# Running the expert stage after the mixer stage, on tokens sorted by expert

### Which function is being tuned?

```python
mod = (_silu(L0_c) @ L0_wmod).reshape(L0_c.shape[0], 6, 1, -1)      # sa, ca, ga, sb, cb, gb
...
y = y @ out_proj_w.T + u                  # y: gated long convolution, u: the modulated norm of x
zm = rmsnorm(y, post_norm_w)
mlp = gelu(zm @ l1_w.T) * (zm @ l2_w.T) @ l3_w.T        # 128 -> 336 -> 128
x = x + ga * (y + mlp)
h = _layernorm(x) * (1 + cb) + sb
top1 = argmax(softmax(h @ gate_w.T))                    # 2 experts
masked = xf[None] * one_hot.T[:, :, None]
hid = relu(einsum("end,edh->enh", masked, w1) + b1)     # 128 -> 512, each expert on its own tokens
expert = einsum("enh,ehd->end", hid, w2) + b2
shared = relu(h @ sw1 + sb1) @ sw2 + sb2                # 128 -> 512 -> 128, all tokens
x = x + gb * (expert.sum(0) + shared)
```

### Which lines change?

The one loop becomes two. The mixer loop (a pipeline over steps with lags 0 to 4) computes the new x and the norm h, and finds the expert by multiplying h by the difference of the gate rows and summing on VectorE. A small product with a triangular matrix of ones counts the tokens in front, which gives each token its place: expert 1 from the front, expert 0 from the back. GpSimd scatters a row of 385 numbers for each token (h, new x, gb, token number) to DRAM. The gain ga is multiplied into the projection's weights by GpSimd (l3g), and x is added by a TensorE product with the identity. The expert loop reads the rows of 512 sorted tokens, in 17 steps: the two experts' sides are tiled from their own ends, and one step may repeat rows of which it writes only its own. In each step the shared expert and one routed expert are computed, 8 chunks up and 8 down; the routed expert's weights are copied from one SBUF tile to another by DMA, chosen by a register. The results are scattered to the output's rows by GpSimd, unwanted rows to spare rows behind it. The contribution of the other expert's biases to a token is added as a constant column.

The core of the diff (lines that were removed are left out; the removed loop is `step3` above):

```diff
+    raw_w = 2 * ff + 3 * hidden
+    split_w = 2 * ff + 2 * hidden
+    EXPERT = 2 * hidden + HC
+    MOD = 6
     RING = 4
+    STEPS = NG + 1
+    ROW = 3 * P + 1
+    FAR = 4 * TOK
+    ROW_SETS = 4
+    X1, GB, ID = P, 2 * P, 3 * P
...
+        def mixer(engine, step, first=4):
+
+            for s in range(first):
+                step(s, s % 4)
+            with engine.Fori(first // 4, NG // 4) as h:
+                for i in range(4):
+                    step(h * 4 + i, i, True)
+            for s in range(NG, NG + 4):
+                step(s, s % 4)
+
+        def experts(engine, step):
+
+            step(0, 0, False, True)
+            step(1, 1, True, True)
+            with engine.Fori(1, STEPS // 2) as h:
+                step(h * 2, 0, True, True)
+                step(h * 2 + 1, 1, True, True)
+            step(STEPS - 1, 0, True, False)
...
+        CHUNKS = 2 * HC
+        DVE_RELU = (3, 5)
...
+            def sorted_tile(t):
+                at = sp.value_load(tile_at[0:1, ds(t, 1)], min_val=0, max_val=TOK - GT)
+                return sorted_dram.ap()[ds(at, GT), :].rearrange("(j p) r -> p j r", p=P)
+
+            def load_h2(t, parity):
+                src = sorted_tile(t)
+                if not (isinstance(t, int) and t < 2):
+                    sp.wait_ge(S["trX"], t - 1)
+                sp.dma_start(h2_in[parity].rearrange("p (j c) -> p j c", c=P), src[:, :, 0:P]).then_inc(h2_sem[parity], 16)
+
+            def load_rest(t, parity):
+                src = sorted_tile(t)
+                if not (isinstance(t, int) and t < 2):
+                    sp.wait_ge(S["out_s"], t - 1)
+                sp.dma_start(rest_in[parity].rearrange("p (j r) -> p j r", r=ROW - P), src[:, :, P:]).then_inc(rest_sem[parity], 16)
+
+            def load_expert(t, of):
+                e = sp.value_load(other[0:1, ds(t, 1)], min_val=0, max_val=1)
+                if not (isinstance(t, int) and t == 0):
+                    if of:
+                        sp.wait_ge(S["ffoT_s"], t)
+                    else:
+                        sp.wait_ge(S["ffn_mm"], t * CHUNKS)
+                        sp.wait_ge(S["hid_hi_s"], t * CHUNKS)
+                sp.dma_start(pick[of][:, :].bitcast(F32), w_both[:, :].bitcast(F32)[:, ds(e * (2 * EXPERT) + of * EXPERT, EXPERT)]).then_inc(S["pick_down" if of else "pick_up"], 16)
+
+            sp.wait_ge(S["extra_s"], 1)
+            load_h2(0, 0)
+            load_expert(0, 0)
+            load_rest(0, 0)
+            load_h2(1, 1)
+
+            def part(t, parity, more=True, last=False):
+                load_expert(t, 1)
+                if more:
+                    load_h2(t + 2, parity)
+                if not last:
+                    load_expert(t + 1, 0)
+                    load_rest(t + 1, 1 - parity)
+
+            for t in range(2):
+                part(t, t)
+            with sp.Fori(1, STEPS // 2 - 1) as h:
+                for i in range(2):
+                    part(h * 2 + i, i)
+            part(STEPS - 3, 0)
+            part(STEPS - 2, 1, False)
+            part(STEPS - 1, 0, False, True)
...
+                def hidden_chunk(k):
+                    bias = W("up_b")[:, k:k + 1] if k < HC else expert_bias(0, k - HC)
+                    if k in DVE_RELU:
+                        act.wait_ge(S["hid_dve"], t * len(DVE_RELU) + DVE_RELU.index(k) + 1)
+                        act.activation(ring(hid_hi, k), ring(hid, k), ACT.Copy).then_inc(S["hid_hi_s"], 1)
+                        return
+                    act.wait_ge(S["ffn_mm"], t * CHUNKS + k + 1)
+                    if prev or k >= RING:
+                        act.wait_ge(S["down_mm"], t * CHUNKS + k - RING + 1)
+                    act.activation(ring(hid, k), UB[k % 4][:, :], ACT.Relu, bias=bias)
+                    act.activation(ring(hid_hi, k), UB[k % 4][:, :], ACT.Relu, bias=bias).then_inc(S["hid_hi_s"], 1)
+
+                for k in range(CHUNKS):
+                    if prev and k == 3:
+                        result(t - 1, 1 - parity)
+                    if more and k == 5:
+                        high_of_input(t + 1, 1 - parity)
+                    hidden_chunk(k)
+
+            def result(t, parity):
+                act.wait_ge(S["down_mm"], (t + 1) * CHUNKS)
+                if not (isinstance(t, int) and t == 0):
+                    act.wait_ge(S["trO"], t)
+                act.activation(ffoT[:, :], DB[parity][:, :], ACT.Identity, bias=expert_bias(1, 0)).then_inc(S["ffoT_s"], 1)
...
+                def gated(n):
+                    dve.wait_ge(S["up_mm"], (s - 2) * LB + 2 * n + 2)
+                    dve.wait_ge(S["gelu_s"], (s - 2) * FFC + n + 1)
+                    m = mlp[:, n * GT:(n + 1) * GT]
+                    dve.tensor_tensor(m, UB[(2 * n + 1) % 4][0:FW, :], m, ALU.mult).then_inc(S["mlp_s"], 1)
+
+                def x1_half(b):
+                    x1 = row_part(rows[(q - 3) % 4], ROW, X1, X1 + P)
+                    js = slice(b * SQT, (b + 1) * SQT)
+                    dve.wait_ge(S["l3_mm"], (s - 3) * SEQ + b + 1)
+                    dve.tensor_tensor(x1[:, js, :], L3B[b][:, :].rearrange("p (j c) -> p j c", c=P)[:, js, :],
+                                      xg[:, :].rearrange("p (j c) -> p j c", c=P)[:, js, :], ALU.add).then_inc(S["x1_s"], 1)
+                    dve.wait_ge(S["x1_s"], (s - 3) * SEQ + b + 1)
+                    for j in range(b * SQT, (b + 1) * SQT):
+                        i = dve.bn_stats(stats[:, 6 * j:6 * j + 6], x1[:, j, :])
+                    return i
+
+                if has(s, 0, loop):
+                    dve.wait_ge(yx2_in[q % 2], loaded(s, q % 2, 32))
+                    wait(dve, "outp", s)
+                    dve.tensor_tensor(yx[:, :], y_now[q % 2][:, :], x2_now[q % 2][:, :], ALU.mult).then_inc(S["yx_s"], 1)
+                if has(s, 4, loop):
+                    h2 = row_part(rows[q], ROW, 0, P)
+                    p3 = product[:, :].rearrange("p (j c) -> p j c", c=P)
+                    dve.wait_ge(S["xhat_s"], s - 3)
+                    dve.wait_ge(cs_in[q % 2], loaded(s - 4, q % 2, 16))
+                    dve.tensor_tensor(tiles(cent[:, :]), tiles(cent[:, :]), per_sequence(cs_rows[q % 2], 0, 2), ALU.mult).then_inc(S["h2a_s"], 1)
+                    dve.wait_ge(S["h2a_s"], s - 3)
+                    dve.tensor_tensor(h2.rearrange("p (b q) c -> p b q c", b=SEQ), tiles(cent[:, :]), per_sequence(cs_rows[q % 2], 1, 2), ALU.add).then_inc(S["h2_s"], 1)
+                    dve.wait_ge(S["h2_s"], s - 3)
+                    dve.tensor_tensor(p3, h2, gate_row[:, :].rearrange("p (o c) -> p o c", o=1).to_broadcast([P, TILES, P]), ALU.mult).then_inc(S["prod_s"], 1)
+                    dve.wait_ge(S["prod_s"], s - 3)
+                    dve.reduce_sum(score[:, :], p3, axis=mybir.AxisListType.X).then_inc(S["score_s"], 1)
+                if has(s, 3, loop):
+                    if has(s, 7, loop):
+                        for j in range(TILES):
+                            dve.wait_ge(sorted_out[j], 16 * (s - 6))
+                    dve.wait_ge(S["gay_s"], s - 2)
+                    x1_half(0)
+                if has(s, 2, loop):
+                    dve.wait_ge(S["zT_hi"], s - 1)
+                    low_part(zT, bank[1], "zT_lo")
+                if has(s, 4, loop):
+                    e = marks[:, TILES:2 * TILES]
+                    dve.wait_ge(S["score_s"], s - 3)
+                    dve.tensor_scalar(e, score[:, :], 0.0, None, ALU.is_gt).then_inc(S["marks_s"], 1)
+                    hold(dve, "marks_s", s - 3)
+                    dve.scalar_tensor_tensor(back[:, :], e, 0.0, from_end[:, ds((s - 4) * TILES, TILES)], ALU.is_equal, ALU.mult).then_inc(S["back_s"], 1)
+                    dve.scalar_tensor_tensor(row_part(rows[q], ROW, ID, ID + 1)[:, :, 0], e, float(FAR), C("token")[:, ds((s - 4) * TILES, TILES)], ALU.mult, ALU.add)
+                if has(s, 3, loop):
+                    x1_half(1).then_inc(S["bn2"], 1)
+                    hold(dve, "bn2", s - 2)
+                    for j in range(TILES):
+                        i = dve.bn_aggr(mv[:, 2 * j:2 * j + 2], stats[:, 6 * j:6 * j + 6])
+                    i.then_inc(S["mean_s"], 1)
+                    dve.wait_ge(S["mean_s"], s - 2)
+                    dve.tensor_scalar(negm[:, :], mv[:, :].rearrange("p (j k) -> p j k", k=2)[:, :, 0], -1.0, None, ALU.mult).then_inc(S["mvar2"], 1)
+                if has(s, 2, loop):
+                    gated(0)
+                    dve.wait_ge(ga_in[q % 2], loaded(s - 2, q % 2, 16))
+                    dve.wait_ge(S["y2_s"], s - 1)
+                    dve.tensor_tensor(tiles(xg[:, :]), tiles(group(s - 2)), per_sequence(ga_rows[q % 2], 0, 1), ALU.mult).then_inc(S["gay_s"], 1)
+                if has(s, 4, loop):
+                    dve.wait_ge(S["pre_s"], s - 3)
+                    dve.wait_ge(S["back_s"], s - 3)
+                    wait(dve, "base_s", s - 4)
+                    if has(s, 6, loop):
```

(236 more changed lines are left out.)

658 lines of the change are left out of this document (245 added, 413 removed).

### Where does the old version spend its time?

One profiled execution on the slowest core, in us unless ns is written; L12 is line 12 of the kernel. 1 busy time (PEld: TensorE's weight loads), 2 busy tenths in 40 slices (PEclk: granted clock), 3 DMA queues, 4 the chain that ended last, 5 costly groups with the idle time before them and its releaser, 6 DMA issues.

```text
span 649.4 us, 11253 instructions
## 1 busy us (share of the span) xinstructions
PE 603.2 (93%) x3102; PEld 431.5 (66%) x3102; DVE 501.2 (77%) x1063; ACT 395.8 (61%) x913; POOL 238.5 (37%) x265
## 2 busy tenths in 40 slices
PE   6889999989255999999999999999999999999997
PEld 3444454547135787777877778777777877778775
DVE  3768888621335898988889898898988889898884
ACT  6458778751231675756656666575756656665565
POOL 7345545410220443414244241433414245241430
PEclk9789999999557999999999999999999999999999
DMA  7667768629702012031120202112031111202001
GB/s 180 193 219 236 245 209 220 226 71 302 246 29 73 1 41 66 24 89 48 40 64 25 70 32 76 48 40 65 24 89 48 40 57 32 66 30 81 16 0 33
DMA packets 58193, 60.03 MB, mean 92 GB/s; under 512 B 2544, under 2 KB 49984, under 8 KB 58048
## 3 DMA queue, kind: packets, MB, share of 16 engines
q1 hardware_dynamic: 53504, 53.00, 26.9%
q10 hardware_dynamic: 4672, 6.82, 3.0%
HBM read 46.95 MB, written 12.86 MB: 92 GB/s over the span
## 4 chain that ended last, share of the span: by engine, by line
PE 83%; DVE 5%; DMA 4%; ACT 3%; issue 2%; POOL 2%; SPq 0%; ACTq 0%; DVEq 0%; POOLq 0%
PE bank L1037 32%; PE bank L1055 21%; PE bank L955 12%; PE bank L1107 6%; PE bank L945 6%; DMA convolved<-stage 3%; PE bank L1072 2%; PE bank L980 2%; DVE hid_lo L351 1%; PE bank L1015 1%; POOL toep_middle L845 1%; DVE hid L740 1%; DMA cst<-setup 1%; DVE mlp L789 0%; DMA y_now<-convolved 0%
## 5 line engine op out<-in xcount | busy, mean ns | idle before, releaser
L351 DVE TENSOR_TENSOR hid_lo<-hid,hid_hi 128x512 fp32r<-128x512 f32 x176 | 150.3, 860 | 26.0 <-ACT hid_hi L530 23.8
L529 ACT ACTIVATE hid<-bank,w_sb 128x512 f32<-128x512 f32 x112 | 76.8, 686 | 77.7 <-PE bank L1037 71.6
L955 PE MATMUL bank<-hT,win_taps 128*128 128x512 f32 (+2 forms) x192 | 90.5, 609 | 0.0
L1037 PE MATMUL bank<-h2T_hi,w_hi 128*128 128x512 f32 x208 | 86.1, 414 | 1.6 <-DVE h2T_lo L743 1.5
L1037 PE MATMUL bank<-h2T_hi,w_lo 128*128 128x512 f32 x208 | 82.7, 398 | 0.0
L1037 PE MATMUL bank<-h2T_lo,w_hi 128*128 128x512 f32 x208 | 82.6, 397 | 0.0
L1055 PE MATMUL bank<-hid_hi,w_down_hi 128*128 128x512 f32 x192 | 80.4, 419 | 1.0 <-DVE hid_lo L351 0.2
L836 POOL TENSOR_SCALAR rstd<-mv 128x4 f32<-128x4 f32 x32 | 7.0, 219 | 193.6 <-DVE mv L688 193.4
L530 ACT ACTIVATE hid_hi<-bank,w_sb 128x512 fp32r<-128x512 f32 x112 | 76.1, 679 | 0.0
L1055 PE MATMUL bank<-hid_lo,w_down_hi 128*128 128x512 f32 x192 | 75.5, 393 | 0.0
L1055 PE MATMUL bank<-hid_hi,w_down_lo 128*128 128x512 f32 x192 | 75.2, 392 | 0.0
(11 more groups left out here) (124 smaller groups left out, 1196.3 us busy)
## 6 DMA issues: line engine op xcount, KB each, us to landing
toep_middle<-filter SPq DMA_DIRECT2D x8, 1024.0 KB, 6.8
toep_front<-filter SPq DMA_DIRECT2D x6, 1024.0 KB, 7.0
mod<-modulation SPq DMA_DIRECT2D x16, 384.0 KB, 3.4
gate_rows<-stage ACTq DMA_DIRECT2D x16, 256.0 KB, 4.2
convolved<-stage SPq DMA_DIRECT2D x16, 256.0 KB, 5.4
xin<-x SPq DMA_DIRECT2D x16, 256.0 KB, 2.8
x_now<-gate_rows SPq DMA_DIRECT2D x16, 256.0 KB, 3.3
y_now<-convolved SPq DMA_DIRECT2D x16, 256.0 KB, 3.0
```

The lines of the kernel that those rows point to most:

```text
L351: engine.tensor_tensor(ring(hid_lo, k), ring(hid, k), ring(hid_hi, k).bitcast(F32), ALU.subtract).then_inc(S["lo_pool" if k in LO_POOL els ...
L529: act.activation(ring(hid, k), UB[q % 4][:, :], ACT.Relu, bias=bias)
L955: i = pe.matmul(by_sequence(dst[:, :])[:, :, lag:], win_taps[:, at:at + P], by_sequence(h[:, :])[:, :, 0:length - lag], start=lag == 0, st ...
L1037: i = pe.matmul(dst, w[:, column:column + width], x[:, :], start=first, stop=last)
```

### How fast was the old version?

| | before |
|---|---|
| median of 3 runs | 647.55 us (646.75 to 649.04) |
| the profiled execution's own time | 651.24 us |
| its span in the trace | 649.4 us |
| PE busy | 603.2 us (93%) |
| DVE busy | 501.2 us (77%) |
| ACT busy | 395.8 us (61%) |
| POOL busy | 238.5 us (37%) |
| DMA moved | 60.03 MB, mean 92 GB/s |

### What did the forecast say?

The last stage was taken as bound by TensorE before, the new mixer loop by VectorE or an equally long chain. Mixer loop's end 408, gap 10, expert loop 214 and last rows 9 gave 641 us, between 618 and 670.

### Did it help?

The kernel now needs 0.63% more time.

The changed kernel takes 652.06 us (median of 4 runs, 650.43 to 652.28), beside 647.33 us for the kernel before in 4 runs (the three of the table and one more): a ratio of 1.0063, with a 95% interval of 1.0038 to 1.0088. The change made the kernel slower by 0.6%, where a time of 641 us was forecast. The profiled execution took 652.11 us, and its span is 650.3 us.

What follows compares the result with a forecast made beforehand.

Steps and rivals of the forecast that it cites:

- the end of the mixer loop: Mixer loop: 205 us of steps and 26 us for filling, draining and the last scatter, ending near 408 us.
- the gap to the first expert product: Between the two loops: reading the table and the first sorted rows costs about 10 us.
- the expert loop: Second loop: 17 steps of 12.6 us, 214 us, with 0.2 us a step added for weight copies.
- the last rows with their scatter: End of the kernel, after the expert loop: 9 us for the last rows and their scatter.
- The mixer step: Mixer loop: 12.8 us a group, 205 us; VectorE put at 11 to 12.5 us, TensorE at about 9.3.
- TensorE's work falls by about 6 us a group: Last stage: 31 triples, 21.6 us a step, become 16 + 6 triples, 15.3 us a group.
- a chain: Mixer loop: a loop of ScalarE, TensorE and VectorE, about as long as VectorE's 11 to 12.5 us.
- The copies of the expert weights: Expert loop: copies of 526 KB take about 4.5 us against a slack of about 5; 0.2 us a step added.
- the bad case: Expert loop: scatters and weight copies collide, 1 us a step, 17 us more, about 660 us; no chance of its own.

### Why was the prediction wrong?

**The main cause.** The change removes products from TensorE, but the new mixer loop is not limited by TensorE: it is busy 142 of 185 us there. Each of its steps takes 13.6 us, and 1.9 of them are lost because VectorE is held up while GpSimd multiplies the gain into the projection's weights. A comparison of four columns on VectorE took 1.95 us in the mean there, and 0.16 us without that multiplication. With that multiplication done once instead of in each step, so with the gain of the other groups left out, the kernel took 627.4 us, 3.1% faster than before, instead of 652.1 us, 0.6% slower. So about 24 us of the outcome hang on GpSimd work that looked free.

**Where the rest went.** Before, 16 steps of 27.9 us made 446 us. After, 16 mixer steps of 13.6 us and 17 expert steps of 12.0 us make 422 us, a saving of 24.5 us. But the ends cost more. Before, the stage spent 472.9 - 446.4 = 26.5 us outside its steps (from 176.5 to 649.4 us); after, 477.1 - 421.9 = 55.2 us (from 173.2 to 650.3 us). So the saving in the steps is more than eaten by the 28.7 us more at the ends, and the stage is 4.2 us longer. It also starts 3.3 us earlier, so that the two profiled executions are only 0.9 us apart in span; the medians are 4.7 us apart, since the profiled execution of the kernel before was 3.9 us above its median. The split into steps and ends is therefore good to some 4 us.

**Step by step.** The forecast was the sum 408 + 10 + 214 + 9 = 641 us: the end of the mixer loop, the gap to the first expert product, the expert loop, the last rows with their scatter. Two terms failed. The mixer step was put at 12.8 us and took 13.6 (13 us more in all), and the tail was put at 9 us and took 20.6 (11.6 more). Three others gave about 15 us back: an earlier start, less for filling and the seam, and a shorter expert loop. The net is 9 us on a span of 650.3, and the measured time is 1.8 us more than the span. By an estimate from these figures, either term alone at its forecast size would have made the change faster (652.1 - 13 = 639 us, or 652.1 - 11.6 = 640.5 us, beside 647.3); both failed, and it became slower.

- *TensorE's work falls by about 6 us a group.* Right for the large products: a triple of 512-column products still takes 0.70 us. TensorE's whole busy time fell by less, from 603 to 531 us, 4.5 us a group, since there is a 17th group of experts and small products were added.
- *VectorE or a chain limits the mixer step at 12.8 us.* That VectorE's stream sets it was right, the size was not: 13.6 us, 13 us more over 16 steps. VectorE's own work was even less than forecast, 9.9 us and 0.6 us of waits for its own results, where 11 to 12.5 us were put. On top came 1.8 us of hold-up and 1.1 us of waiting for the scaled rows, which ScalarE makes from GpSimd's inverse roots. The stage started 4 us earlier and its filling, draining and seam took 4 us less than put, so that the first expert product came at 423 instead of 418 us.
- *GpSimd's work was left out of the sum.* This is the step of the reasoning that failed for the mixer loop. The forecast puts GpSimd's multiplication of the weights and its power at nothing and gives no reason; the multiplication cost 1.9 us a step. The kernel before shows the effect in its own trace: four identical normalising instructions of VectorE took 2.17 us beside one of GpSimd's products, and 1.14 us when GpSimd was idle.

```profile
201.45 1.14 DVE L674 SCALAR_TENSOR_TENSOR znorm<-cent,rstd,mod 128x128 f32<-128x128 f32 x4 [0.48 <-POOL rstd L838]
...
452.90 1.42 POOL L351 TENSOR_TENSOR hid_lo<-hid,hid_hi 128x512 fp32r<-128x512 f32 x1
453.09 2.17 DVE L674 SCALAR_TENSOR_TENSOR znorm<-cent,rstd,mod 128x128 f32<-128x128 f32 x4
```

- *A power on 8 columns.* The 4-column power took 1.0 us before; the 8-column one takes 2.0 us in the mean and stands in the ring statistics, root, scaled rows, norm. With a plain product in its place the kernel took 637.0 us and the step 12.8 us. With the gain's products out of the way as well, it was worth only 0.26 us more a step, which is what the wait for the scaled rows still had to give (0.4 us became 0.1).
- *The copies of the expert weights might stall TensorE by 0.2 us a step, in the bad case by 1 us.* They did not: the copy of the down weights (pick_down) landed 3.0 us after its issue and the expert steps are 12.0 us. The expert loop took 206.7 us, 7 us less than put.
- *The tail takes 9 us.* It took 20.6 us, the other step that failed: the forecast priced one set of scatters and left out that two sets follow each other through one buffer. The last product ends at 629.7 us; then GpSimd issues four scatters (630.5 to 635.3), VectorE waits for them to land until 636.65 before it may write the same buffer, and four more scatters follow from 639.4 to 644.2 us; 6.1 us later the kernel ends. With two buffers for the output rows the tail took 16.7 us, and the ratio to the kernel before fell from 1.0063 to 1.0005. The rest of the tail was not taken apart by a run. The kernel before stored its last group with one ordinary DMA, issued about 3 us before its end.
- *The seam.* From the last MLP product (394.0 us) to the first expert product (423.0 us) TensorE is nearly idle. Two groups of scatters stand one after the other (401.2 to 414.1 us), 3 us pass until they land and 3 more until the first sorted rows are read. With plain stores instead of scatters, so without sorting, the seam was 24 us and the kernel took 631.6 us; the larger part of that gain came from a mixer step of 12.4 us, since GpSimd, free of scatters, did the gain's products sooner, beside instructions of VectorE that they do not hold up.

**What the hold-up is.** It follows GpSimd's products and not one instruction of VectorE. With the comparison moved ahead of them, the next small instruction went from 0.16 to 1.375 us, and the kernel still took 647.7 us. Held up were the comparison (SBUF to SBUF) and an instruction with two inputs in SBUF; not held up was `zT_lo`, the low part of the MLP's input, which reads one input from PSUM and one from SBUF: with plain stores in place of the scatters it ran beside the same products in eight of nine steps, from its start to its end, and took 0.67 us as elsewhere. By the Trainium skill, SBUF — State Buffer, "Who interferes with whom", GpSimd and VectorE share a pair of ports; a VectorE instruction with two SBUF inputs contends with a GpSimd one that reads SBUF, one with at most one SBUF input, outside the 2-port modes, does not. The instruction with two inputs and `zT_lo` agree with this. The comparison has one input in SBUF, so by this rule it contends only in a 2-port mode, and no trace shows its mode. Of such a mode the section says that whoever issues first "gets the shared pair for the whole instruction". The recorded starts do not bear this out here: the comparison at 303.62 us starts 0.57 us before the products at 304.19 us, and ends only when both have ended.

**It goes both ways.** GpSimd's power took 2.35 us in the steps in which VectorE's product xg (two inputs in SBUF, 0.68 us) ran beside it, and 1.67 us in the others; the plain product in its place took 0.87 and 0.20 us. The difference is the whole length of xg. So a part of VectorE's 1.1 us of waiting for the scaled rows may come from its own instruction, which holds up the power; this was not isolated.

**What stays open.** With the gain's products and the power both out of the way the kernel took 621.5 us with a step of 11.5 us, and VectorE and TensorE were each busy for about 86%. VectorE's work is 9.9 us of that step, 0.8 us are waits for the MLP's products, and the rest are mostly waits for its own results. Which chain makes the MLP's products late was not told apart. With plain stores in place of the scatters the step fell by 1.3 us: the hold-up by 1.1 and the wait for the scaled rows by 0.4, while the wait for the MLP's products grew by 0.2. Whether the traffic of the scatters has a part in this was not isolated.

### What carries over to other kernels?

When work is moved to an engine that has time left, look at which instructions of its neighbour run at the same moment: 2 us of GpSimd products cost nearly 2 us of VectorE's stream in each step here, and moving one victim only passed the hold-up to the next. Splitting a loop in two removes the overlap of one half with the other, so price the seam and the tail from the chain of DMA issues, landings and buffer waits in them, as carefully as the steps. Storing a group's rows by scatter behind the last product is four issues and a landing, not one store; where two such sets share one buffer, the second also waits for the first to land.

### What did the hardware show that I had not expected?

- A VectorE comparison of 128x4 took up to 2.58 us while GpSimd worked on SBUF, and 0.16 us otherwise. The other way round, GpSimd's 128x4 scaling of the variance took 1.05 us beside VectorE's product xg (388.16 us), and 0.19 us alone.
- GpSimd's power of 8 columns took 1.67 us and that of 4 columns 1.04 us when xg did not run beside them; a product of 8 columns took 0.20 us.
- GpSimd needs 1.05 us in the mean (0.96 at least) and a gap of 0.30 us for each scatter of 128 rows, whether a row has 1540 or 512 bytes.
- After 15 us of idle time TensorE's 512-column products started 0.43 us apart up to the ninth and 0.23 us apart from the tenth on; the granted clock was 0.50 from 404 to 425 us and 1.00 from 427 us on, so it was at its lower level of 1.2 GHz in most of the seam and back at 2.4 GHz about 4 us into the loop.
